# A decoder layer in five stages: expert products over 64 rows, inputs of later stages in the query buffers, stores moved to SyncE

**Profile.** The page is one execution under the profiler, slowest core; times in us unless marked ns, Lnnn a source line. Parts: engine busy times, 40 slices in busy tenths (PEclk is TensorE's granted clock), DMA queues, the critical chain, the costliest instruction groups (busy, mean ns, idle before and its releaser), DMA issues. The chain is left out here.

```text
span 3194.9 us, 42271 instructions
## 1 busy us (share of the span) xinstructions
PE 2996.2 (94%) x15688; PEld 1722.8 (54%) x15688; DVE 1813.1 (57%) x3439; ACT 1518.6 (48%) x2861; POOL 1620.7 (51%) x699
## 2 busy tenths in 40 slices
PE   7977999999999999999999999996858999999996
PEld 6865555554455554555544555532644666555653
DVE  3365888875687774788755788701642333233333
ACT  2232355666555666556666556663224333433332
POOL 1011167779567799467787577797531110111110
PEclk9988799999999999999999999997978999999998
DMA  4559234458544559344568344454983110111000
GB/s 184 201 182 269 77 101 115 113 121 177 142 116 105 122 120 208 108 116 101 122 146 170 110 118 98 112 117 122 321 270 89 53 53 1 53 54 53 27 27 14
DMA packets 133283, 384.04 MB, mean 120 GB/s; under 512 B 12224, under 2 KB 28096, under 8 KB 111584
## 3 DMA queue, kind: packets, MB, share of 16 engines
q0 software_dynamic: 36192, 222.05, 26.9%
q1 hardware_dynamic: 90048, 148.07, 17.0%
q10 hardware_dynamic: 6848, 11.31, 1.2%
HBM read 124.03 MB, written 79.17 MB: 64 GB/s over the span
## 5 line engine op out<-in xcount | busy, mean ns | idle before, releaser
L859 ACT ACTIVATE pT<-s_bank 128x512 f32<-128x512 f32 (+5 forms) x2176 | 1088.7, 581 | 722.7 <-PE s_bank L1019 548.0
L878 DVE TENSOR_REDUCE row_max<-m_bank 128x1 f32<-128x512 f32 (+4 forms) x2240 | 1258.5, 626 | 296.0 <-PE m_bank L972 166.0
L797 POOL TENSOR_TENSOR part_sum<-part_sum,pT 128x2048 f32<-128x2048 f32 x236 | 1103.3, 4675 | 119.4 <-ACT pT L859 112.0
L1019 PE MATMUL s_bank<-q_sb,k_sb 104*128 104x512 f32 (+3 forms) x2176 | 864.9, 426 | 18.6 <-ACT pT L859 15.8
L972 PE MATMUL m_bank<-k_sb,q_sb 96*128 96x512 f32 (+4 forms) x2240 | 811.9, 408 | 26.1 <-DMA q_sb<-qT_hi 20.8
L1019 PEld LDWEIGHTS s_bank<-q_sb,k_sb 104*128 104x128 f32 x2176 | 412.8, 192 | 295.9 <-ACT pT L859 205.6
L972 PEld LDWEIGHTS m_bank<-k_sb,q_sb 96*128 96x128 f32 x2240 | 423.7, 196 | 209.5 <-DVE row_max L878 118.9
L1036 PE MATMUL o_bank<-pT,v_sb 128*32 128x512 f32 (+5 forms) x4352 | 503.4, 580 | 0.0
L1421 POOL TENSOR_TENSOR f_var_eps<-f_mean_var,eps 128x4 f32<-128x4 f32 x8 | 1.6, 203 | 583.9 <-DVE f_mean_var L1585 583.9
L797 POOL TENSOR_TENSOR part_sum<-pT 128x2048 f32<-128x2048 f32 x28 | 127.8, 4564 | 266.9 <-ACT pT L859 216.7
L1036 PEld LDWEIGHTS o_bank<-pT,v_sb 128*32 128x32 f32 (+1 forms) x4352 | 114.0, 110 | 231.7 <-issue 146.5
(11 more groups left out here) (196 smaller groups left out, 3371.0 us busy)
## 6 DMA issues: line engine op xcount, KB each, us to landing
moved_sum<-pT POOLq DMA_DIRECT2D x168, 1024.0 KB, 7.0
q_sb<-qT_hi SPq DMA_DIRECT2D x64, 256.0 KB, 5.0
k_sb<-kT_hi SPq DMA_DIRECT2D x48, 256.0 KB, 8.6
qT_hi<-q_hi POOLq DMA_DIRECT2D x8, 1024.0 KB, 6.9
qT_lo<-q_lo POOLq DMA_DIRECT2D x8, 1024.0 KB, 9.0
q_sb<-qT_lo SPq DMA_DIRECT2D x32, 256.0 KB, 4.6
aT<-o_sb ACTq DMA_DIRECT2D x32, 256.0 KB, 5.1
a_in<-aT SPq DMA_DIRECT2D x8, 1024.0 KB, 9.2
```

The lines of the kernel that those rows point to most:

```text
L797: pool.tensor_tensor(total, pT[:, slot(S - 1), :, q0:] if j and kt == 1 else total, pT[:, slot(S), :, q0:], ALU.add).then_inc(pool_added, 1)
L859: act.activation(pT[0:rows, slot(S), item, q0:], s_bank[(HG * S + item) % S_RING][0:rows, q0:], ACT.Exp, scale=SCALE).then_inc(exp_done, 1)
L878: dve.tensor_reduce(row_max[:, j % 2, r, h, c:c + 1], m_bank[p % M_BANKS][:, 0:n], AX_X, ALU.max).then_inc(unit_max, 1)
L1019: mm = pe.matmul(out[:, q0:], k_sb[0:R_END, h, at:at + P], q_sb[j % QBUFS][0:R_END, h, q0:], start=True, stop=kt < 4 * j)
```

**Old kernel.**

| | before |
|---|---|
| median of 3 runs | 3199.61 us (3195.72 to 3200.17) |
| profiled execution, its own time | 3196.54 us |
| its span | 3194.9 us |
| mean granted TensorE clock | 0.963 |
| PE (TensorE) busy | 2996.2 us, 94% |
| DVE (VectorE) busy | 1813.1 us, 57% |
| ACT (ScalarE) busy | 1518.6 us, 48% |
| POOL (GpSimd) busy | 1620.7 us, 51% |
| bytes moved by DMA | 384.04 MB |

**Computes.**

```python
x = x + attention(ctx, layernorm(x))          # softmax(q k / sqrt(32), causal) v, then Wo
n = layernorm(x)
spikes = sigmoid(n @ W_enc + b_enc)           # 512 -> 1024
cont = spikes @ W_s2c + b_s2c                 # 1024 -> 64
gate = top-2 of softmax(cont @ Wr + br), renormalised
h = relu(einsum("tm,emh->eth", cont, W1) + b1)   # 8 experts, 64 -> 512
y = einsum("eth,ehm->etm", h, W2) + b2           # 512 -> 64
moe = einsum("etm,te->tm", y, gate)
x = x + layernorm(sigmoid(moe @ W_c2s + b_c2s) @ W_dec + b_dec) * ln_g + ln_b
```

**Modification.** The three products of the first expert matmul are now made over 64 rows each. Rows 0 to 63 hold one expert of a pair and rows 64 to 127 the other; high and low parts of W1 lie side by side, W1 is loaded once through one stage, and the matmuls of the two experts alternate. The buffers of query rows (`q_sb`) are placed outside the stages. The x blocks and normalised blocks of the queries, the first inputs of the output projection and the first inputs of the encoder use the same memory at other times, so that each stage's first input is loaded in the stage before. The first x block is normalised at the end of the key stage. Stores of keys, values and queries are issued by SyncE, the queries' one block behind its loads. Of attention's first keys and values two chunks of seven are loaded in the query stage, with the query rows of block 0, and the other five in attention.

```diff
 # project_keys_values, SyncE (the same three stores leave GpSimd)
-                    else:
+                    if isinstance(b, int) and b == 1:
                         load_ahead(sp)
...
+                    hold(sp, bank_free, 4 + JOBS * b + DC, passed)
+                    sp.dma_start(kT_hi[:, cols].rearrange("(c p) n -> p c n", p=P), as_f32(k_hi[:, u, :, 0:n])).then_inc(k_stored[u], 16)
+                    sp.dma_start(kT_lo[:, cols].rearrange("(c p) n -> p c n", p=P), as_f32(k_lo[:, u, :, 0:n])).then_inc(k_stored[u], 16)
+
+                    hold(sp, bank_free, 4 + JOBS * b + DC + n // P, passed)
+                    sp.dma_start(v_dram[cols, :].rearrange("(t p) n -> p t n", p=P), v_out[:, u, 0:n // P]).then_inc(v_stored[u], 16)
 # VectorE, last block of keys
+                    if not more:
+                        rows.statistics(dve, 0, 0, 0)
+                        rows.normalise(dve, 0, 0)
 # project_queries, SyncE (GpSimd's two stores go)
+                    if not isinstance(b, int) or b > 0:
+                        store(b - 1, 1 - u)
+                    if isinstance(b, int) and b == 2 * PAIRS + 1:
                         load_first(sp)
...
+                store(QB - 1, 1)
 # ScalarE and VectorE wait there for the keys' stores before their first block
+                for sem, n in keys_stored:
+                    act.wait_ge(sem, n)
 # attend, SyncE
-                for j in range(QBUFS):
+                for j in range(1, QBUFS):
 
                     hold(sp, q_stored[j % 2], 32 * (j // 2 + 1), passed)
                     load_q(0, j)
+                    load_k(0, j + 1)
+                    load_v(0, j + 1)
+                for c in range(QBUFS + 1, KB):
+                    load_k(0, c)
+                    load_v(0, c)
...
+                    if g == NG - 1 and s == FIRST_STEP[QB - 1] + STORE + DEN_AFTER + 2:
+
+                        load_behind(sp)
 # project_output, SyncE, behind block 6
+                        hold(sp, a_lo_ready, DC * QB, passed)
+                        hold(sp, t_stored, 32 * (QB - 2), passed)
+                        load_behind(sp)
 # feed_forward
-                for n, stage in enumerate((y, hT)):
-                    for top in (0, M):
-                        act.dma_start(stage[top:top + M, :, :], w["W1"][n * E // 2:(n + 1) * E // 2].rearrange("e m n -> m e n")
-                                      ).then_inc(w1_loaded[n], 16)
+                w1 = w["W1"].rearrange("(p k) m n -> k m p n", k=2)
+                for k in range(2):
+                    act.dma_start(hT[k * M:(k + 1) * M, :, :], w1[k]).then_inc(w1_loaded, 16)
...
-                        for part in range(2):
-                            mm = pe.matmul(dst[:, :], w1_parts[:, 2 * p + half, c * P:(c + 1) * P], c_parts[:, part],
-                                           start=part == 0, stop=part == 1)
-                        mm.then_inc(ring_done, 1)
+                        for n, (ww, part) in enumerate(((w1_hi, 0), (w1_hi, 1), (w1_lo, 0))):
+                            for k in range(2):
+                                rows = slice(k * M, (k + 1) * M)
+                                mm = pe.matmul(dst[k][:, :], ww[rows, p, c * P:(c + 1) * P], c_parts[rows, part], start=n == 0, stop=n == 2)
+                                if n == 2:
+                                    mm.then_inc(ring_done, 1)
 # decoder_layer: loads handed to the stage before
+        def load_output_inputs(sp):
+
+            for u in range(2):
+                hold(sp, a_stored[u], 16 * (QB // 2 * (NG - 1) + 3), inputs_passed)
+                sp.dma_start(a_in[u][:, :, :], aT[:, u * BLK:(u + 1) * BLK].rearrange("(c p) n -> p c n", p=P)).then_inc(a_loaded[u], 16)
+            sp.dma_start(o_x_in[0][:, :, :], a["x"][0:BLK, :].rearrange("(t p) n -> p t n", p=P)).then_inc(o_x_loaded[0], 16)
...
+            def load_first(sp):
+
+                hold(sp, rows.xn_ready, 4 * (QB - 1), passed)
+                hold(sp, q_stored[0], 32, passed)
+                load_query_rows(sp, 0, 0)
+                for sem, n in keys_stored:
+                    hold(sp, sem, n, passed)
+                for c in range(2):
+                    load_keys(sp, kT_hi, kT_lo, k_sb, k_loaded, 0, c)
+                    load_values(sp, v_dram, v_sb, v_loaded, 0, c)
```

More of the change, by code:

```diff
@@ L71, in sem, with project_keys_values @@
         return self.ctx.enter_context(self.nc.semaphore(name))
-def project_keys_values(nc, ctxT, wkT, wvT, bk, bv, kT_hi, kT_lo, v_dram, k_stored, v_stored, load_ahead):
+def project_keys_values(nc, ctxT, wkT, wvT, bk, bv, kT_hi, kT_lo, v_dram, k_stored, v_stored, load_ahead, rows):
     ctx = ExitStack()
@@ L122, in _, with body @@
                 sp.dma_start(w_in[:, 1], wvT.rearrange("(c p) n -> p c n", p=P)).then_inc(w_loaded[1], 16)
-                def load_next(b, u, before, more):
+                def body(b, u, before, more):
                     if more:
@@ L129, in load_next @@
                             "(c p) n -> p c n", p=P)).then_inc(c_loaded[1 - u], 16)
-                    else:
+                    if isinstance(b, int) and b == 1:
                         load_ahead(sp)
-                blocks(sp, load_next)
+                    n = BLK if more else N_LAST
+                    cols = bass.ds(b * BLK, n)
+                    hold(sp, bank_free, 4 + JOBS * b + DC, passed)
[3 more added lines that the diff above has]
+                    sp.dma_start(v_dram[cols, :].rearrange("(t p) n -> p t n", p=P), v_out[:, u, 0:n // P]).then_inc(v_stored[u], 16)
+                blocks(sp, body)
             @block.gpsimd
@@ L137, in _ @@
                 pool.dma_start(bv_all[:, :], bv.partition_broadcast(P)).then_inc(bias_loaded, 16)
[L139 to L149, removed]
+                rows.invert(pool, 0, 0)
             @block.scalar
@@ L235, in _, with __init__, statistics, invert @@
                 blocks(pe, body)
-def project_queries(nc, x, bq, ident, neg_half, eps, qT_hi, qT_lo, w_in, x_first, first_loaded, q_stored, fill_rows, spread_rows, load_first):
+class QueryRows:
+    def __init__(self, t, x_in, xn, first_loaded, neg_half, eps):
+        self.x_in, self.xn, self.neg_half, self.eps = x_in, xn, neg_half, eps
+        self.bq_col = t.sb("bq_col", [P, DC])
+        self.stats = t.sb("q_stats", [P, 2, 4, 6])
+        self.mean_var = t.sb("q_mean_var", [P, 2, 4, 2])
+        self.var_eps = t.sb("q_var_eps", [P, 2, 4])
+        self.rstd = t.sb("q_rstd", [P, 2, 4])
+        self.x_loaded = [first_loaded, t.sem("x_loaded1")]
+        self.stats_ready, self.mv_ready, self.eps_ready = t.sem("q_stats_ready"), t.sem("q_mv_ready"), t.sem("q_eps_ready")
+        self.rstd_ready, self.xn_ready = t.sem("q_rstd_ready"), t.sem("xn_ready")
+        self.passed_dve = t.sem("q_dve_passed")
+    def statistics(self, dve, b, u, before):
+        dve.wait_ge(self.x_loaded[u], 16 * (before + 1))
+        for k in range(4):
+            dve.bn_stats(self.stats[:, u, k], self.x_in[u][:, k]).then_inc(self.stats_ready, 1)
+        hold(dve, self.stats_ready, 4 * (b + 1), self.passed_dve)
+        for k in range(4):
+            dve.bn_aggr(self.mean_var[:, u, k], self.stats[:, u, k]).then_inc(self.mv_ready, 1)
+    def invert(self, pool, b, u):
+        pool.wait_ge(self.mv_ready, 4 * (b + 1))
+        pool.tensor_tensor(self.var_eps[:, u], self.mean_var[:, u, :, 1], self.eps[:, :], ALU.add).then_inc(self.eps_ready, 1)
+        pool.wait_ge(self.eps_ready, b + 1)
+        pool.tensor_tensor(self.rstd[:, u], self.var_eps[:, u], self.neg_half[:, 0:4], ALU.pow).then_inc(self.rstd_ready, 1)
+    def normalise(self, dve, b, u):
+        dve.wait_ge(self.rstd_ready, b + 1)
+        for k in range(4):
+            dve.tensor_scalar(self.xn[u][:, k], self.x_in[u][:, k], self.mean_var[:, u, k, 0:1], self.rstd[:, u, k:k + 1],
+                              ALU.subtract, ALU.mult).then_inc(self.xn_ready, 1)
+def project_queries(nc, x, bq, ident, neg_half, eps, qT_hi, qT_lo, w_in, rows, keys_stored, first_loaded, q_stored, fill_rows, spread_rows, load_first):
     ctx = ExitStack()
@@ L245, in project_queries @@
         wq_hi, wq_lo = t.sb("wq_hi", [P, DC, D], F32R), t.sb("wq_lo", [P, DC, D], F32R)
[L246 to L253, removed]
+        x_in, xn, x_loaded, xn_ready = rows.x_in, rows.xn, rows.x_loaded, rows.xn_ready
+        bq_col = rows.bq_col
         xT_hi, xT_lo = t.sb("xT_hi", [P, 2, DC, BLK], F32R), t.sb("xT_lo", [P, 2, DC, BLK], F32R)
@@ L290, in process, with store @@
                         hold(sp, xn_ready, 4 * b, passed)
-                        sp.dma_start(x_in[:, 1 - u], x[bass.ds((b + 1) * BLK, BLK), :].rearrange(
+                        sp.dma_start(x_in[1 - u][:, :, :], x[bass.ds((b + 1) * BLK, BLK), :].rearrange(
                             "(t p) n -> p t n", p=P)).then_inc(x_loaded[1 - u], 16)
-                    if isinstance(b, int) and b == 2 * PAIRS:
+                    if not isinstance(b, int) or b > 0:
```

(102 more changed lines are left out.)

70 lines of the change are left out of this document (23 added, 47 removed).

**Effect.** Change in run time: -0.31%.

| | before | after |
|---|---|---|
| median of 12 runs | 3196.82 us (3189.34 to 3202.42) | 3186.40 us (3175.93 to 3194.70) |
| ratio, 95% interval | | 0.9969 (0.9957 to 0.9981) |
| span of the profiled execution | 3194.9 us | 3182.9 us |
| mean granted TensorE clock | 0.963 | 0.963 |
| PE busy | 2996.2 us | 2967.5 us |

The account below looks back on a forecast made before the run. The prediction took a chain through every stage as the bound, TensorE limiting the experts; 26 (experts), 15 (attention), 6 (output projection) and 11 (encoder) sum to 58 us, from 3199.6 to about 3142 us, range 3112 to 3184 us.

Parts of the forecast that it names:

- The experts: Expert steps: six 64-row matmuls replace four of 128 rows, 0.2 us saved a step, 16 steps in 8 blocks, 26 us.
- the start of the feed-forward: Encoder's wait for input: small loads stand behind fewer bytes and W1 is loaded once less, 11 us back.
- the output projection: Start of the output projection: ScalarE's 5.90 us wait for its input goes, 6 us of the 20.55 us wait.
- The start of attention: Wait of 20.77 us after the last query matmul: rows and two key chunks there beforehand, stores off GpSimd, 15 us back.
- The remark that SyncE's stores might cost some of the gain: Stores on SyncE ahead of its loads may cost some of the 58 us; no size given.
- The strongest rival: Experts: row halves run one after the other, about 0.5 us lost a step, 65 us, time about 3232 us; slower 0.11.
- The queries: Start of the queries: no gain, since their second x block is loaded where it was.

**Why the prediction was wrong, point by point.**

**Where the difference lies.** The kernel got faster, as forecast, but by some 10 us where 58 were forecast. The two profiled executions differ by 12.0 us, 46 less than the forecast. Up to attention's first scores the changed kernel took 19.4 us more, where 15 us less were forecast: 34.4 of the 46 us. The experts gained 16.9 us of 26, the start of the feed-forward 7.2 of 11, the output projection 4.0 of 6. Attention behind its first scores gained 3.3 us that nobody had forecast.

**The start of attention: the step that failed.** The prediction said that the query rows and two chunks of keys are there beforehand, that the stores leave GpSimd's queue, and that 15 us come back of a wait of 20.77 us. The first matmul of attention did come 12.9 us earlier. But the first score came 19.4 us later, 348.10 us against 328.72. The prediction priced the wait that stood there and put nothing on what the moved loads would do to the next transfer on the same queue. That transfer is 48 KB, the row of maxima copied to the other heads, which SyncE issues. Its data were ready at 318 us; it was issued at 335.57, behind the query rows and the chunks of keys and values that the change had put at this place; and TensorE idled 26.50 us for it. The remark that SyncE's stores might cost some of the gain looked at the stores, and put no number on it. What the stores cost there was not measured apart.

**The main cause of the small result is this 48 KB transfer behind the bulk loads in SyncE's queue, and an experiment shows it.** With this one transfer issued by ScalarE and nothing else changed, the first score came at 324.14 us and the kernel took 3163.32 us, ratio 0.9884 to the kernel before, where the change as made has 0.9969. That is 27 us of the 48 us that separate the forecast 58 from the measured 10; by the medians of the two kernels it is 23 us. Even so the first score came only 4.6 us earlier than in the kernel before, and not 15: TensorE still waited 5.93 us for the query rows of the second block and 5.36 us for the transfer.

Two runs show that the place of the loads has to be chosen for more than one transfer. With the transfer left on SyncE but put ahead of most of the loads, the first exponential of the scores came 28 us earlier, yet the kernel took 3172.08 us, ratio 0.9915, because the next row of maxima then waited 11.87 us behind the same loads. With all seven chunks of first keys and values loaded in the query stage again, ahead of its last store, the kernel took 3186.97 us, ratio 0.9956, and the first score came at 348.08 us: the last store of queries was issued only at 317.20.

Two things add up in that wait. One is the place in SyncE's order, which moving the transfer to another queue removes. The other is that the DMA engines are full: their busy share between 285 and 350 us is 1.02 against 0.64 before, and even in ScalarE's queue the transfer took 9.0 us to the first score (share 1.09 in that time), against 3.6 us in the kernel before (share 0.65). The Trainium skill, page "DMA: Bandwidth & Descriptors", section "Queues, rings and completion order", says that SyncE and ScalarE each have a ring on each of the same 16 engines, and that descriptors of a ring are consumed in its order; the traces agree, with 12.5 us behind the loads in their queue, 9.0 us beside them in another, and 3.3 us ahead of them in their own.

**The experts: right in mechanism, the term was 26 and the stretch gained 16.9 us.** The two row halves run side by side. Six matmuls of 64 rows take 0.90 us from their start to the next group's (2722.61 to 2723.51), 0.15 us each, where four of 128 rows took 1.13 us, 0.28 us each. A step takes 1.91 us instead of 2.14, so 0.23 us is saved, a little more than the 0.2 forecast. The strongest rival, halves one after the other at 1.6 to 1.7 us, did not happen. The Trainium skill, page "TensorE: Matmul & The Clock Gate", section "Part 3: Packing small matmuls — row/col tiling", says that the array can be addressed in tiles of 32 by 32 and then runs several matmuls at the same time; for the two halves of 64 rows here the trace agrees with it, by the 0.15 us.

What failed is the count. With 16 steps, 0.23 us would make 3.7 us a block, and the eight blocks gained 16.9 us, 2.1 each. Most of the missing 1.6 us is lost in new waits around the gates and at the last step. The timeline of PE in one block of the kernel after, with its idle times:

```profile
2733.51 0.60 PE L1698 MATMUL acc<-ident,gate 128*8 128x128 f32 x4 [0.19 <-DVE gate L1610]
...
2738.74 0.97 PE L1672 MATMUL ring<-c_parts,wo_w 64*128 64x512 f32 x6 [0.47 <-ACT y L1477]
...
2758.28 1.08 PE L1684 MATMUL acc<-raw,w 128*64 128x512 f32 x4 [0.41 <-ACT raw L1483]
```

TensorE now reaches the gate before VectorE has it (0.19 us), waits for two free banks behind the four gate copies where one was enough (0.47 us), and waits for ScalarE's last pair of results (0.41 us): 1.1 us a block of waits that the same block of the kernel before does not have. Where the other half of a microsecond goes stays open. The prediction multiplied one step by 128 and did not look at the ends of the row of steps.

With the experts' part alone on the kernel before, the time was 3173.36 us, ratio 0.9912: this part gives more than the whole change does, so the rest of the change, as it was made, cost time.

**The output projection: forecast 6 us, the stretch gained 4.0 us.** ScalarE's wait of 5.90 us for its input is gone, and the first matmul waits 16.07 us instead of 20.55. What the prediction missed is the next wait: GpSimd, which makes the low parts, now waits for the load of the bias that is issued at the stage's start (idle 7.67 us until `bo_all`). The gain repeats: the stretch, from attention's last copy to this first matmul, took 30.2 to 30.7 us in all four kernels with this part, and 34.6 and 34.7 us in the two without.

**The feed-forward's start: forecast 11 us, the stretch up to the experts' first result gained 7.2 us.** The prediction took ScalarE's wait for the small loads as the bound, and expected it to shrink because they stand behind fewer bytes; it went from 19.87 us to 16.64 only. With the experts' part alone, without the early input, the same stretch gained 5.2 us. So by these single executions the single load and copy of W1 carry most of it, and the early encoder input 2 us. The input is loaded ahead of the last stores of the output projection in SyncE's queue: from the issue of the last store to the first issue in the next stage it took 11.1 us (2380.32 to 2391.41), where it took 6.8 us before (2367.96 to 2374.78). Part of the gain of the early input may have been paid there, at the barrier; that order was not tried the other way, so this is not shown.

**The queries: forecast nothing, and nothing came.** Their first matmul starts 6.9 us earlier (169.59 us against 176.44), and then TensorE waits 6.15 us for the second normalised block instead of 2.20, as that x block is loaded where it was. The last query matmul starts at 289.96 us, where it started at 289.82 before.

**What to carry to other kernels.**

When loads are moved across a stage's boundary, list what stands behind them in the same queue, not only what waits in front of them: a 48 KB transfer on the critical path cost 23 to 27 us because it shared a queue with some 8.5 MB, most of which the first scores did not need, as they began 24 us earlier with the same loads under way. A small transfer that releases the work belongs in a queue without bulk loads. The other way, the bulk behind several of these transfers, was not tried; behind the first alone it struck the second. And a saving per step is to be multiplied by the steps that are still bound by the same engine afterwards; the ends of the loop are priced apart.

**What the runs showed of the hardware that was not expected.**

A transfer of 48 KB took 12.5 us from issue to use behind queued loads, 9.0 us in another engine's queue while the DMA engines were full (share 1.09), and 3.3 to 3.6 us when they were not (shares 0.49 and 0.65). SyncE's own issues grew longer deep in a row of loads: with the transfer put ahead of the loads, two issues of key loads took 0.91 us at its front (317.40) and 4.84 us further back in it (326.69). Float32r matmuls of 64 rows in the two halves of the array overlapped with almost no loss: 0.15 us each, where matmuls of 128 rows follow each other at 0.23 us in the encoder.
